# A decoder kernel on one core: where the search's flag is reduced over the partitions

## The chip, the cores and the metric

The kernel runs on one NeuronCore of a Trainium2 chip. The metric is the device time of one execution in microseconds (us). The core's engines work side by side, each through its own queue in order, and wait for one another on semaphores: TensorE (PE; its weight loads are PEld), VectorE (DVE), ScalarE (ACT), GpSimd (POOL) and SyncE (SP), which issues the large DMAs.

## The reference

Three blocks over x (16 x 64 tokens of 512 numbers, so 1024 tokens), each followed by a layernorm. The first is the one that matters here:

```
s = silu(x @ w_gate.T)                     # 1024 x 1376
k = 688                                    # half of 1376
_, idx = top_k(-abs(s), k)                 # the 688 smallest magnitudes of each token
s[idx] = 0
x = layernorm(x + (s * (x @ w_up.T)) @ w_down.T)
```

The second block is attention over a context of 64 positions (16 heads of 8 x 4), the third a base projection with a LoRA that a router picks (2 of 8 experts). The profile's first 290 us are the first block.

## The kernel before, in words

The 1024 tokens are worked in NT = 8 tiles of 128 tokens (a token to a partition). Weights are transposed on the chip first and split into a high and a low part, so that three fast matmuls (L531 to L533, `mm3`) stand for one exact one. Then comes a loop over the tiles in which each engine has its own list in a fixed order.

TensorE, in its loop for t: `gate_up(t+1)`, that is the gate matmuls of tile t+1 (36), the transposes of x for tile t+2 (`x_turn`, L557, 4 matmuls into bank M0), the up matmuls of tile t+1 (36); then `h_turn_down(t)`: 11 transposes of the masked product (L598, in groups of 4, 4 and 3) and 22 matmuls with w_down (L605). The first group of transposes waits for `masked`, the second for `xT_lo` of tile t+2, which VectorE writes. In the last loop `h_turn_down(7)` has a transpose of weights for the next block after each pair of down matmuls (`beside_down`, L544), and six such weight units (`REST[0:R0]`) stand ahead of it.

ScalarE: silu of a tile's gate (L916), its magnitude (L920), and the high part of x (L904).

VectorE, in its loop for t: `search(t+1)`, `sum1(t)`, `apply_mask(t+1)`, `norm1(t)`. The search finds for each token the threshold that keeps 688 magnitudes: four counts over 1376 columns (L1131) with Newton-like steps, then the sixteen largest below the best count's threshold (L1153 to L1157). Between the counts stand `x_lo(t+2)` (L1177) and `product(t+1)` (L1173). It ends with a flag (L1168, semaphore `bad_seen`) that is 1 in a partition whose token the fast search did not settle. If any partition's flag is set, `bisect` must run for the tile. `sum1` adds the residual (L1197) and takes mean and variance (L1190, L1191). `norm1` (L1204) needs the reciprocal root `rstd`, which GpSimd computes.

GpSimd, in its loop for t: the maximum of the flag over the partitions (L448, semaphore `flag_summed`), and then `rstd_` for tile t-1: two instructions on one column (L443, L444) that wait for `v1_done` of VectorE.

`apply_mask` waits for `flag_summed`, reads the one number into a register, branches over `bisect`, and masks the product (L1186). Ahead of the loop stand `search(0)`, `apply_mask(0)` and `biases()` (three copies out of PSUM banks 6 and 7; the x transposes of tile 2 wait for two of them).

Of the kernel before, what the change touches and what calls it, by code (L numbers as in the profile page):

```python
# [5 lines left out]
P = 128  # L6
# [31 lines left out]
def decoder_kernel(nc, x, ctx_in, w_gate, w_up, w_down, wq, bq, wk, bk, wv, bv, interference, amp, wo, bo,  # L38
# [23 lines left out]
    with ExitStack() as stack:  # L62
# [127 lines left out]
        gate_ps = ps[:, 0:3, :].rearrange("p b n -> p (b n)")  # L190
        up_ps = ps[:, 3:6, :].rearrange("p b n -> p (b n)")
        M0, M1 = ps[:, 6, :], ps[:, 7, :]
        score_ps = [ps[:, 0, :], ps[:, 1, :]]
        ptr_ps = [ps[:, 2, :], ps[:, 3, :]]
        av_ps, base_ps = ps[:, 4, :], ps[:, 5, :]
# [206 lines left out]
        def _(pool):  # L402
# [41 lines left out]
                nc.gpsimd.tensor_tensor(rstd[:], veps[:], half[:], ALU.pow).then_inc(sm[stage_r], 1)  # L444

            for t in range(NT):
                pool.wait_ge(sm["bad_seen"], t + 1)
                nc.gpsimd.partition_all_reduce(flag_all[:], flag[:, 2:3], P,  # L448
                                               bass.bass_isa.ReduceOp.max).then_inc(sm["flag_summed"], 1)
                if t >= 1:  # L450
                    rstd_("v1_done", "r1_done", t - 1)

# [55 lines left out]
        def _(pe):  # L508
# [26 lines left out]
            def turn_units(which, first=None):  # L535
                for u in which:
                    n, (mms, _, rows, cols), _, _ = units_all[u]
                    if u == (unit_end[n - 1] if n else 0):
                        pe.wait_ge(stage_sem[slot_no[n]], stage_count[n])
                    bank = bank_of(u)  # L540
                    if any(bank_of(v) == bank for v in range(which[0] if first is None else first, u)):
                        pe.wait_ge(*evac_of(last_in(bank, u)))
                    for cs, lhs, rhs, m in mms:
                        ins = mm(ps[0:m, bank, cs], lhs, rhs, start=True, stop=True,  # L544
                                 is_transpose=None if rhs.tensor is blk[:].tensor else True)
                    ins.then_inc(sm["unit_mm"], 1)

            def x_turn(t):
                pe.wait_ge(sm["x_first" if t == 0 else "x_rest"], 16)
                if t == 1:  # L550
                    pe.wait_ge(sm["xT_lo"], 1)
                if t == 2:
                    pe.wait_ge(sm["bias_done"], 2)
                if t >= 3:
                    pe.wait_ge(sm["y1_done"], t - 2)
                for c in range(KC):
                    ins = nc.tensor.transpose(M0[:, c * P:(c + 1) * P], xs[:, t, c * P:(c + 1) * P], ident[:])  # L557
                ins.then_inc(sm["xT_mm"], 1)

            def gate_up(t, beside=None):  # L560

                pe.wait_ge(sm["xT_lo"], t + 1)
                for w, acc, done, free in ((wg2, gate_ps, "gate_mm", "silu_done"), (wu2, up_ps, "up_mm", "prod_done")):
                    if t >= 1:
                        pe.wait_ge(sm[free], t)
                    for n0 in range(0, I, 512):
                        n1 = min(I, n0 + 512)
                        for c in range(KC):
                            ins = mm3(acc[:, n0:n1], [v[:, c, :] for v in xT2[t % 2]], [v[:, c, n0:n1] for v in w],
                                      c == 0, c == KC - 1)  # L570
                        if beside and done == "gate_mm":
                            if n1 == I:
                                ins.then_inc(sm[done], 1)
                            beside(n0 // 512)
                    if not (beside and done == "gate_mm"):
                        ins.then_inc(sm[done], 1)
                    if done == "gate_mm" and t + 1 < NT:
                        x_turn(t + 1)

            def h_turn_down(t, beside=()):  # L580

# [48 lines left out]
            for t in range(NT):  # L630
                if t + 1 < NT:
                    gate_up(t + 1)
                if t == NT - 1:

                    pe.wait_ge(sm["silu_done"], NT)
                    pe.wait_ge(sm["prod_done"], NT)
                    turn_units(REST[0:R0])
                if t < NT - 1:
                    h_turn_down(t)

# [417 lines left out]
        def _(dve):  # L1058
# [25 lines left out]
            def biases():  # L1084
                dve.wait_ge(sm["bias_mm"], 1)
                V.tensor_copy(bk_f[:], ps[:, 6, 0:2 * KC - 1:2])
                V.tensor_copy(bq_f[:], ps[:, 6, 1:2 * KC:2]).then_inc(sm["bias_done"], 1)
                V.tensor_copy(bv_f[:], ps[:, 7, :]).then_inc(sm["bias_done"], 1)
# [33 lines left out]
            def search(t):  # L1122
                a = mag[t % 2]
                s = msum[:, t % 2:t % 2 + 1]
                dve.wait_ge(sm["mag_done"], t + 1)
                for i, d in enumerate(STEPS):
                    V.tensor_scalar(step[:, i:i + 1], s, -d * SLOPE / I / KEEP_OUT, None, ALU.mult)
                step_(V.tensor_scalar(tcol[:, 0:1], s, GUESS / I, None, ALU.mult))
                for i in range(COUNTS):

                    ins = V.tensor_scalar(junk[:, 0:I], a, tcol[:, i:i + 1], None, ALU.is_lt, ALU.add,  # L1131
                                          accum_out=ccol[:, i:i + 1])
                    if i == 1 and t + 1 < NT:
                        x_lo(t + 1)
                    if i == 2:
                        product(t)
                    if i < COUNTS - 1:

                        ins = V.scalar_tensor_tensor(tpre[:], step[:, i:i + 1], -float(AIM), tcol[:, i:i + 1],
                                                     ALU.mult, ALU.add)  # L1140
                    step_(ins)
                    if i < COUNTS - 1:
                        step_(V.scalar_tensor_tensor(tcol[:, i + 1:i + 2], ccol[:, i:i + 1], step[:, i:i + 1], tpre[:],
                                                     ALU.mult, ALU.add))

                step_(V.tensor_scalar(okc[:], ccol[:], float(KEEP_OUT) + 0.5, None, ALU.is_lt))
                V.tensor_tensor(okt[:], okc[:], tcol[:], ALU.mult)
                step_(V.tensor_tensor(okc[:], okc[:], ccol[:], ALU.mult))
                V.tensor_reduce(lo[:, 0:1], okt[:], AX.X, ALU.max)
                step_(V.tensor_reduce(lo[:, 1:2], okc[:], AX.X, ALU.max))  # L1150

                V.tensor_scalar(lo[:, 2:3], lo[:, 1:2], -1.0, float(KEEP_OUT), ALU.mult, ALU.add)
                step_(V.tensor_scalar(cand, a, lo[:, 0:1], -BIG, ALU.is_lt, ALU.mult))  # L1153
                step_(V.tensor_tensor(cand, cand, a, ALU.subtract))  # L1154
                step_(V.max(top[:, 0:8], cand))  # L1155
                step_(V.match_replace(cand, top[:, 0:8], cand, -2 * BIG))  # L1156
                step_(V.max(top[:, 8:16], cand))  # L1157

                j = lo[:, 2:3]
                V.tensor_scalar(flag[:, 0:1], j, float(CANDIDATES) - 0.5, None, ALU.is_gt)  # L1160
                step_(V.scalar_tensor_tensor(pick[:, 0:16], iota16[:, 0:16], j, top[:, 0:16], ALU.is_equal, ALU.mult))
                step_(V.scalar_tensor_tensor(pick2[:, 0:16], iota16[:, 1:17], j, top[:, 0:16], ALU.is_equal, ALU.mult))
                V.tensor_reduce(thr[:, 1:2], pick[:, 0:16], AX.X, ALU.min)
                step_(V.tensor_reduce(flag[:, 1:2], pick2[:, 0:16], AX.X, ALU.min))
                V.tensor_scalar(thr[:, 0:1], thr[:, 1:2], -1.0, None, ALU.mult)

                step_(V.tensor_tensor(flag[:, 1:2], flag[:, 1:2], thr[:, 1:2], ALU.is_equal))
                V.tensor_tensor(flag[:, 2:3], flag[:, 0:1], flag[:, 1:2], ALU.max).then_inc(sm["bad_seen"], 1)  # L1168
# [10 lines left out]

            def apply_mask(t):  # L1180
                dve.wait_ge(sm["flag_summed"], t + 1)
                bad = dve.value_load(flag_all[0:1, 0:1].bitcast(I32), min_val=0, max_val=0x7fffffff)
                with dve.If(bad != 0):
                    bisect(t)
                dve.wait_ge(sm["prod_done"], t + 1)
                V.scalar_tensor_tensor(prod[t % 2], mag[t % 2], thr[:, 0:1], prod[t % 2],  # L1186
                                       ALU.is_ge, ALU.mult).then_inc(sm["masked"], 1)
# [19 lines left out]
            units_lo(dve, GATE_UP)  # L1207
            interference()
            search(0)
            apply_mask(0)  # L1210
            biases()
            for t in range(NT):
                if t + 1 < NT:
                    search(t + 1)
# [275 lines left out]
```

## Time and profile before

| what | value |
|---|---|
| time, median of 3 runs (lowest to highest) | 626.2 us (624.87 to 627.29) |
| the profiled execution's span | 621.1 us |
| what the median has beyond that span | 5.1 us |
| PE busy / DVE busy / ACT busy / POOL busy | 558.1 / 441.7 / 195.9 / 85.0 us |
| chain that ended last, by engine | PE 43%, DVE 36%, issue 13% |
| mean granted TensorE clock | 0.971 |

The profile is one execution. Its times are counted from the span's start; the profile has no time of its own for the execution beyond the span. A busy share is a mean over three blocks that have different limits, so the stretch that a change touches has to be looked at by itself: here 62 to 290 us. "Issue" in the chain is time in which an engine waited for nothing that the profile shows. Clock 1.00 is 2.4 GHz, 0.50 is 1.2 GHz.

### The profile page before, as it was taken

The page shows a single profiled execution, that of the slowest core. Times are in us where ns is not written, and L with a number is a line of the kernel's source. Part 1 is how long each engine was busy: PE and PEld are TensorE (multiplying, and loading weights), DVE is VectorE, ACT ScalarE, POOL GpSimd, SP SyncE. Part 2 cuts the span into 40 slices and gives each one's busy share as a digit, 9 for nine tenths or more (in the row PEclk, how much of TensorE's full clock was granted, in tenths as well). Part 3 has the DMA queues.
Part 4 walks back from the last instruction along what each step waited for, and adds up shares of the span by engine and source line. Part 5 has one row for each costly group of instructions (what it writes and reads, how often), then busy time and mean ns, then how long its engine had stood idle before and what let it go on. Part 6 is the DMA issues. An engine that isn't in the chain of part 4 may idle for free.

```text
span 621.1 us, 8623 instructions
## 1 busy us (share of the span) xinstructions
PE 558.1 (90%) x3080; PEld 448.0 (72%) x3080; DVE 441.7 (71%) x1006; ACT 195.9 (32%) x381; POOL 85.0 (14%) x202
## 2 busy tenths in 40 slices
PE   4987999989899899788998999999999999999954
PEld 4876775848485757556877898887978879787833
DVE  2588769696969696745377667876788767887743
ACT  3442321212120302223334425344343344454401
POOL 6000000000000000002321021210222103140210
PEclk9989999999899999969999999999999999999977
DMA  8925000000000000224010001000000000000000
GB/s 260 341 68 183 1 1 1 0 1 1 0 2 0 2 0 1 91 79 103 35 34 3 1 1 35 18 1 17 2 2 18 2 17 1 18 1 18 0 18 17
DMA packets 15148, 21.63 MB, mean 35 GB/s; under 512 B 4920, under 2 KB 5432, under 8 KB 15104
## 3 DMA queue, kind: packets, MB, share of 16 engines
q1 hardware_dynamic: 14784, 20.53, 10.4%
q0 software_dynamic: 320, 0.53, 0.3%
q8 instruction: 25, 0.41, 0.3%
q14 instruction: 19, 0.16, 0.1%
HBM read 18.96 MB, written 2.10 MB: 34 GB/s over the span
## 4 chain that ended last, share of the span: by engine, by line
PE 43%; DVE 36%; issue 13%; ACT 3%; DMA 3%; POOL 1%; SPq 0%; POOLq 0%; DVEq 0%; ACTq 0%
PE ps L531 7%; PE ps L533 7%; PE ps L532 7%; PE ps L741 6%; DVE work L1131 6%; PE ps L717 4%; PE ps L544 4%; PE ps L727 3%; DVE smax L1231 2%; DVE work L1156 2%; DVE top L1157 2%; DVE top L1155 2%; DVE work L1154 2%; DMA stage<-in_L_attn_w_gate 2%; DVE stats L1190 2%
## 5 line engine op out<-in xcount | busy, mean ns | idle before, releaser
L531 PE MATMUL ps<-wsplit,xsplit 128*128 128x512 f32 (+1 forms) x288 | 117.8, 409 | 5.6 <-DVE xsplit L1448 4.3
L533 PE MATMUL ps<-wsplit,xsplit 128*128 128x512 f32 (+1 forms) x288 | 110.8, 385 | 0.0
L532 PE MATMUL ps<-wsplit,xsplit 128*128 128x512 f32 (+1 forms) x288 | 110.7, 384 | 0.0
L605 PE MATMUL ps<-wdT,work 128*128 128x512 f32 (+1 forms) x176 | 84.5, 629 | 1.8 <-ACT work L904 1.8
L960 ACT ACTIVATE stage<-stage 128x512 f32<-128x512 f32 x64 | 40.4, 631 | 121.2 <-DVE stage L1240 121.0
L531 PEld LDWEIGHTS ps<-wsplit,xsplit 128*128 128x128 f32 x288 | 55.5, 193 | 18.0 <-DVE xsplit L1448 6.0
L904 ACT ACTIVATE work<-ps 128x512 f32<-128x512 f32 (+1 forms) x96 | 50.2, 541 | 55.6 <-PE ps L598 46.6
L717 PE MATMUL ps<-wdT 128*128 128x256 f32 x256 | 66.7, 383 | 0.4 <-POOL wdT L478 0.4
L532 PEld LDWEIGHTS ps<-wsplit,xsplit 128*128 128x128 f32 x288 | 55.7, 193 | 10.4 <-issue 1.4
L533 PEld LDWEIGHTS ps<-wsplit,xsplit 128*128 128x128 f32 x288 | 55.3, 192 | 10.1
L605 PEld LDWEIGHTS ps<-wdT,work 128*128 128x128 f32 (+1 forms) x176 | 33.8, 201 | 39.2 <-issue 35.6
L1131 DVE TENSOR_SCALAR_CACHE_REDUCE work<-work,tcol 128x1376 bf16<-128x1376 f32 x32 | 52.7, 1646 | 1.1
L717 PEld LDWEIGHTS ps<-wdT 128*128 128x128 f32 x256 | 45.3, 190 | 8.0 <-issue 2.9
L1231 DVE TENSOR_REDUCE smax<-ps 128x8 f32<-128x512 f32 x64 | 43.9, 685 | 8.6 <-PE ps L717 8.2
L916 ACT ACTIVATE work<-ps 128x1376 f32<-128x1376 f32 x8 | 10.6, 1320 | 113.9 <-PE ps L533 113.9
L1240 DVE TENSOR_TENSOR stage<-ps,smax 128x512 f32<-128x512 f32 x64 | 44.3, 692 | 2.2
L361 DVE TENSOR_TENSOR wsplit<-ps,wsplit 128x512 fp32r<-128x512 f32 (+1 forms) x44 | 27.4, 657 | 24.3 <-ACT wsplit L354 24.2
L727 PE MATMUL ps<-ident,stage 128*128 128x128 f32 x256 | 39.3, 276 | 3.7 <-ACT stage L960 3.4
L354 ACT ACTIVATE wsplit<-ps 128x512 fp32r<-128x512 f32 (+1 forms) x44 | 24.2, 575 | 51.7 <-PE ps L544 51.4
L531 PE MATMUL ps<-xsplit,wsplit 128*128 128x256 f32 x128 | 37.8, 295 | 2.9 <-DVE xsplit L1356 2.9
L727 PEld LDWEIGHTS ps<-ident,stage 128*128 128x128 f32 x256 | 30.0, 141 | 12.7 <-ACT stage L960 9.6
L443 POOL TENSOR_SCALAR veps<-mv 128x1 f32<-128x1 f32 x24 | 5.5, 230 | 231.2 <-DVE mv L1191 180.3
(155 smaller groups left out, 915.6 us busy)
## 6 DMA issues: line engine op xcount, KB each, us to landing
stage<-in_L_attn_w_gate SPq DMA_DIRECT2D x2, 1024.0 KB, 5.7
work<-in_L_attn_w_up SPq DMA_DIRECT2D x2, 1024.0 KB, 16.2
stage<-in_L_attn_w_down SPq DMA_DIRECT2D x2, 1024.0 KB, 5.1
work<-in_ctx SPq DMA_DIRECT2D x8, 256.0 KB, 2.6
out<-work SPq DMA_DIRECT2D x8, 256.0 KB, 2.0
xs<-in_x SPq DMA_DIRECT2D x1, 1792.0 KB, 16.2
stage<-in_L_xattn_Wk SPq DMA_DIRECT2D x1, 1024.0 KB, 7.0
stage<-in_L_xattn_Wv SPq DMA_DIRECT2D x1, 1024.0 KB
```

The costliest lines, as they stand in the source:

```text
L531: mm(dst, a[1], b[0], start=first, stop=False)
L532: mm(dst, a[0], b[1], start=False, stop=False)
L533: return mm(dst, a[0], b[0], start=False, stop=last)
L605: ins = mm(M0[:, :], hT[0:m, c, :], wdT[0:m, c, :], start=(c == 0), stop=(c == IC - 1))
L717: ins = mm(score_ps[g % 2][:, mp * 256:(mp + 1) * 256], qx[:, c, b, 2 * mp:2 * mp + 2, :], kx[:, c, b, :, :], start=True, stop=True)
L727: ins = nc.tensor.transpose(ptr_ps[g % 2][:, k4 * P:(k4 + 1) * P], pr[g % 2][:, k4 * P:(k4 + 1) * P], ident[:])
L741: ins = mm(av_ps[:, o0:o0 + 2 * W33], pT[g % 2][:, k4 * P:(k4 + 1) * P], vx[u % VXN][:, b, 2 * c + hp, :, :], start=True, stop=True)
L904: cp = lambda o_, i_: nc.scalar.activation(o_, i_, ACT.Copy)
L960: nc.scalar.activation(pr[g % 2], sub[g % 2], ACT.Exp).then_inc(sm["exp_done"], 1)
L1131: ins = V.tensor_scalar(junk[:, 0:I], a, tcol[:, i:i + 1], None, ALU.is_lt, ALU.add, accum_out=ccol[:, i:i + 1])
L1231: V.tensor_reduce(smax[:, g % 2, :], sc, AX.X, ALU.max).then_inc(sm["max_done"], 1)
L1240: V.tensor_tensor(sub[g % 2].rearrange("p (r k) -> p r k", k=S), sc, mb, ALU.subtract).then_inc(sm["sub_done"], 1)
```

## The change

The reduction of the flag over the partitions leaves GpSimd. TensorE multiplies the flag column with a column of -0.5 (`half`, which GpSimd uses as an exponent) into one element of bank 7. VectorE compares that element with -0.25 into the first element of `flag_all`, and reads this into its register as before. TensorE does it for tile t-1 after the gate matmuls and the x transposes of tile t, and for the last tile after the six weight units. `biases()` moves ahead of `apply_mask(0)`.

```diff
+        flag_ps = ps[0:1, 7, 0:1]
...
             for t in range(NT):
-                pool.wait_ge(sm["bad_seen"], t + 1)
-                nc.gpsimd.partition_all_reduce(flag_all[:], flag[:, 2:3], P,
-                                               bass.bass_isa.ReduceOp.max).then_inc(sm["flag_summed"], 1)
                 if t >= 1:
                     rstd_("v1_done", "r1_done", t - 1)
...
+            def flag_sum(t):
+
+                pe.wait_ge(sm["bad_seen"], t + 1)
+                mm(flag_ps, flag[:, 2:3], half[:, :], start=True, stop=True).then_inc(sm["flag_summed"], 1)
...
                     if done == "gate_mm" and t + 1 < NT:
                         x_turn(t + 1)
+                    if done == "gate_mm" and t >= 1:
+                        flag_sum(t - 1)
...
                     turn_units(REST[0:R0])
+                    flag_sum(t)
...
             def apply_mask(t):
                 dve.wait_ge(sm["flag_summed"], t + 1)
+                step_(V.tensor_scalar(flag_all[0:1, :], flag_ps, -0.25, None, ALU.is_lt))
                 bad = dve.value_load(flag_all[0:1, 0:1].bitcast(I32), min_val=0, max_val=0x7fffffff)
...
             search(0)
+            biases()
             apply_mask(0)
-            biases()
```

## Rows read from the trace of the kernel before

**Rows 1.** Waits of DVE, 62 to 262 us: us in total, times, longest.

```profile
DVE xs L1204 <- POOL rstd L444: 27.4, 6, 5.1
```

**Rows 2.** Waits of PE, 62 to 290 us.

```profile
PE ps L598 <- DVE xsplit L1177: 7.3, 5, 2.3
```

**Rows 3.** Chain of waits, 142 to 172.5 us: start us, us, what.

```profile
144.96 0.19 DVE mv L1191
145.15 5.90 issue
```

**Rows 4.** DVE in order of time: start us, us, line, op, tiles, [idle before, releaser].

```profile
65.82 0.28 DVE L1127 TENSOR_SCALAR step<-msum 128x1 f32<-128x1 f32 x3 [3.02 <-ACT work L920]
...
88.21 1.65 DVE L1186 SCALAR_TENSOR_TENSOR work<-work,thr 128x1376 f32<-128x1376 f32 x1 [1.01 <-issue]
...
145.82 1.65 DVE L1186 SCALAR_TENSOR_TENSOR work<-work,thr 128x1376 f32<-128x1376 f32 x1 [0.68 <-issue]
152.02 0.55 DVE L1204 TENSOR_SCALAR xs<-work,mv,rstd 128x512 f32<-128x512 f32 x1 [4.54 <-POOL rstd L444]
...
156.43 0.69 DVE L1177 TENSOR_TENSOR xsplit<-ps,xsplit 128x512 fp32r<-128x512 f32 x1
...
172.15 0.16 DVE L1168 TENSOR_TENSOR flag<-flag 128x1 f32<-128x1 f32 x1
```

**Rows 5.** POOL in order of time, at two places, and one row by line.

```profile
143.72 0.38 POOL L448 PARTITION_ALL_REDUCE flag_all<-flag  x1 [20.46 <-DVE flag L1168]
...
292.41 0.22 POOL L443 TENSOR_SCALAR veps<-mv 128x1 f32<-128x1 f32 x1 [2.24 <-DVE mv L1191]
...
L448 POOLq MODIFY_POOL_CONFIG  x14: 1/11/11, 11.6 to 238.6; - x14
```

**Rows 6.** PE in order of time, 53 to 277 us.

```profile
53.41 1.05 PE L524 MATMUL ps<-bcol,blk 128*128 128x2 f32 x8 [0.78 <-ACT wdT L354]
...
62.95 0.63 PE L557 MATMUL ps<-ident,xs 128*128 128x128 f32 x4
...
70.92 1.03 PE L598 MATMUL ps<-ident,work 128*128 128x128 f32 x8
...
72.69 9.71 PE L605 MATMUL ps<-wdT,work 128*128 128x512 f32 x22
...
89.73 0.60 PE L557 MATMUL ps<-ident,xs 128*128 128x128 f32 x4
...
157.17 0.98 PE L598 MATMUL ps<-ident,work 128*128 128x128 f32 x7 [1.81 <-DVE xsplit L1177]
158.52 11.36 PE L605 MATMUL ps<-wdT,work 128*128 128x512 f32 x22 [0.36 <-ACT work L904]
...
242.42 1.03 PE L598 MATMUL ps<-ident,work 128*128 128x128 f32 x8
...
262.44 1.06 PE L598 MATMUL ps<-ident,work 128*128 128x128 f32 x8 [3.18 <-DVE work L1186]
...
264.25 2.07 PE L605 MATMUL ps<-wdT,work 128*128 128x512 f32 x2
269.25 2.08 PE L544 MATMUL ps<-blk,stage 128*128 128x128 f32 x8 [2.94 <-DVE wsplit L361]
...
274.53 1.02 PE L605 MATMUL ps<-wdT,work 128*128 128x512 f32 x2
...
276.28 1.02 PE L605 MATMUL ps<-wdT,work 128*128 128x512 f32 x2
```

**Rows 7.** Stretches: us, busy us of each engine (count), granted TensorE clock, DMA share, GB/s.

```profile
126.00:130.00 4.00, 1.32 (x10) 0.95 (x9) 3.89 (x7) 1.46 (x4) 0.00 (x0) 1.00 0.00 0
158.50:163.00 4.50, 4.48 (x7) 2.04 (x8) 4.36 (x10) 0.40 (x2) 0.00 (x0) 0.62 0.00 0
...
264.20:274.60 10.40, 7.46 (x22) 4.81 (x22) 4.73 (x8) 1.14 (x3) 0.85 (x2) 0.51 0.03 12
```

**Rows 8.** DMA issues: engine, KB, us from issue to landing.

```profile
stage<-in_L_xattn_Wq SPq DMA_DIRECT2D x1, 1024.0 KB, 7.4
```

## The prediction

> **What bounds the kernel now.** Start with the two lists of waits, taken for 62 to 290 us alone, since only there does the flag play a part. VectorE waits six times, 27.4 us in all, for the reciprocal root of GpSimd [rows 1]. TensorE waits five times, 7.3 us in all, for the low part of x that VectorE writes inside its search [rows 2]. So GpSimd holds VectorE and VectorE holds TensorE. The chain of waits says where GpSimd spends the time: after the variance is there at 145.15 the chain has 5.90 us of "issue", in which nothing shows, before the first of GpSimd's two one-column instructions [rows 3]. GpSimd in order of time gives the cause: that gap comes right after the all-reduce, while at 292.41, where no all-reduce stands ahead, the same instruction starts 0.17 us after the variance, which ended at 292.24 [rows 5]. The loop round this is VectorE's own work from `norm1` to the next variance plus this gap: `norm1` starts at 152.02, the flag is finished at 172.3, and the next round's `norm1` comes 28.8 us after the last. TensorE in order of time shows what it could do: from one x turn to the next 62.95 to 89.73, 26.78 us, in a round in which it waited only 0.25 us for ScalarE [rows 6].
>
> **What the change removes.** The eight all-reduces, with the 14 configuration instructions that belong to their line [rows 5]. With the all-reduce the 5.9 us gap goes, so the root is there about 1.1 us after the variance (0.17, two instructions of 0.2 and 0.6 us, and hand-overs) and is late for nobody. What is late next is the mask's own flag, because it now comes from TensorE's queue.
>
> The Trainium skill speaks here in another sense. The row shows 5.9 us ahead of an ordinary instruction that follows the all-reduce. The page "GPSIMD Engine Reference", section "2.1 Instruction dispatch", says that the first call of a freshly loaded kernel costs about 6 us that no instruction shows. Read to the letter, that price would fall on the all-reduce, whose configuration is issued long before it, and the gap behind it would be something else and could stay; this is the second rival below. The same page's "4.1 Engine selection" sends reductions along the partitions to GpSimd; no row here has a reason for it with one column.
>
> **What it adds on TensorE.** Eight flag matmuls of one column, each two instructions, since fp32 matmuls show as two here. The nearest row is four matmuls with two columns, eight instructions in 1.05 us [rows 6]: 0.26 us of the queue each, and about 0.38 us until the result is written (0.13 apart, 0.25 long). Between 0.13 and 0.6 us is possible. Behind the flag's wait in TensorE's queue stand the up matmuls and the whole `h_turn_down`. It finds the flag ready: `norm1` to the flag takes 172.31 - 152.02 = 20.3 us [rows 4], and the round is some 27, so the wait has about 3 us of cover.
>
> **What it adds on VectorE.** One compare of one element, then the register load and branch that stood there before. Call d the time from the start of the x turn to the start of the mask. x turn 0.40 (four transposes; they show 0.6 with their tails), flag matmul 0.38, hand-over 0.05, compare 0.2 (three one-column operations take 0.28 in [rows 4], and this one reads PSUM), register load and branch 1.0. The last is from the mask's idle time ahead of it, 0.68 and 1.01 in [rows 4], of which I take the longer one, because the load can no longer run under the variance. d = 2.0 us. The low end is 0.4 + 0.25 + 0.1 + 0.68 = 1.4. No row has a register load right behind a write, so the high end is a second such time on top: 3.0. All of VectorE stands behind this wait: mask, `norm1` and the next search.
>
> **The new round.** It is the longer of two loops. TensorE alone: 26.78 + 0.26 = 27.04. The loop through VectorE: d, mask 1.65, `norm1` to the low part of x 4.41 (152.02 to 156.43), from there to the second group of transposes 0.74 (to 157.17), rest of the transposes 1.35 (to 158.52), down and gate at full clock 17.04 (72.69 to 89.73): 25.2 + d = 27.2 [rows 4, 6]. They meet at d = 1.85, so I am on the edge and take 27.2. VectorE's own work is 24.5 us a round (28.8 less the 4.54 us of waiting, plus 0.2) and doesn't bind.
>
> **The sum.** From the first `h_turn_down` (70.92) to the seventh (242.42) are 171.5 us, six rounds [rows 6]. New: 27.04 for the first, which has no `norm1`, and 5 x 27.2 = 136.0; the seventh gate has no x turn behind it, 0.40 less: 162.6. With one flag matmul ahead of the first (0.26) that is 8.6 us gained. It has two parts: the waits of [rows 2], of which up to 0.2 us a round stays, and TensorE's clock. In two of these rounds the down matmuls take 11.36 instead of 9.71 us, with a clock of 0.62 in the stretch (part 1.2 GHz) after a wait of 1.8 us; another wait of over 2 us was not followed by that [rows 6, 7]. With waits of 0.2 I expect none.
>
> The last tile: TensorE takes 16.84 us from 242.42 to the end of the six weight units (262.44 - 3.18) and then waits 3.18 us for the mask. New: 0.38 + 0.05 + 0.2 + 1.0 + 1.65 + 0.14 = 3.4, so 0.2 us lost. Then the part that is easily overlooked: after the mask TensorE stood 2.94 us more, until VectorE had emptied a bank, because that came behind the late `norm1`, and it ran at half clock (0.51) from 264.2 to 274.6 [rows 6, 7]. The work from 264.25 to 274.53 is two down pairs and two weight units, 2 x 1.75 = 3.5 us at full clock (274.53 to 276.28 is one of each). The root is now in time, `norm1` (0.5) and one bank (0.6) fit under transposes and down matmuls (2.7). I leave one slow stretch of the size seen in a round (1.65), since the 3 us wait remains: 10.3 - 3.5 - 1.65 = 5.1 us gained.
>
> Total 8.6 - 0.2 + 5.1 = 13.5 us. From the span 621.1 that gives 607.6; with the 5.1 us outside it, 612.7, which is also the median less 13.5.
>
> **Edits at nothing.** `biases()` ahead of the first mask: VectorE waited 3.02 us for ScalarE at 65.82 [rows 4], and the new first mask ends at about 62.95 + 2.0 + 1.65 = 66.6, 0.8 us past it; `h_turn_down(0)` is due for that mask only at 71. Without that cover the first round grows by 0.8 at most. The query weights (1 MB) must now arrive sooner after the weight units: issued some 4.8 us after the first of them and landed 7.4 later, 12.2 [rows 8], needed at 5.35 + 3.4 + 1.81 + 2 x 1.75 + 0.86 = 14.9, so 2.7 us of cover. The attention, from 290 us on, only moves forward.
>
> **The rivals.**
> First, the round trip is slower than I think: d = 3.0. For it: no row shows a register load right after its write. Against: d needs three hand-overs, none over 0.1 us in this trace. Then a round is 28.2 and the last mask 1 us later: 6 us given back, 618.7, or some 3 more if waits of over 1 us bring the slow clock in two rounds: 622.
> Second, the 5.9 us gap is not the all-reduce's and stays. For it, the letter of the rule above. Against, the start after 0.17 us at 292.41. Then VectorE's own loop keeps 28.8 us, the mask hides in the gap, and the time is 626.4.
> Third, slower: TensorE's wait for the low part of x grows to about 2 us in each round, and each is followed by half clock. This is one mechanism at one place, the second transposes, with d and 1.65 us as its price: the round is 26.85 + d. It decides from about d = 2.5: six rounds of 29.35 less 0.4 are 175.7, so 4.2 us lost against 171.5, which is what the tail then still brings (4.9 less the later mask). At d = 3.5 a round is 30.35, six are 10.2 us longer than before, the tail gives 3.4, and the time is 633. Against: 2.3 us of waiting at 126 to 128.4 kept clock 1.00 [rows 7].
>
> **How the numbers follow.** Forecast 0.73, at 612.7, its own range 609.5 (d under 1.85, no slow stretch in the tail) to 616. Slow round trip 0.12, gap stays 0.07, slow clock each round 0.05; the 0.03 left are for luck of the clock in the attention, of either sign. Range 608.5 to 620.5. Half a per cent, some 3 us, is about what can be told from no change. Faster 0.86, same 0.08, slower 0.06.
>
> **What would show it.** Right: no all-reduce and no configuration rows; the first instruction of the root within 0.3 us of the variance; x turns 27.0 to 27.3 us apart; VectorE's idle ahead of L1186 turned into a wait of some 3 us for TensorE; TensorE's wait for L1177 under 0.5 us; clock 1.00 from 62 to 250 us; the weight unit that was at 269.25 at about 257. Wrong: "issue" of 5.9 us still ahead of L443 (second rival); d over 2.5 by the distance from L557 to L1186 (first); clock under 0.8 at each down stretch (third); TensorE waiting for L1168 at the flag matmul, which would mean that VectorE binds.

## The result and the profile after

The changed kernel takes 606.8 us (median of 4 executions, 606.0 to 608.7) against 626.1 us for the kernel before, measured beside it (624.9 to 627.3). The ratio is 0.971, with a 95% interval of 0.968 to 0.974: 19.3 us less, where 13.5 were forecast. The time lies 1.7 us below the low end of the range on record (608.5).

The profiled execution has a span of 605.4 us and took 607.25 us as a whole. In the changed kernel the lines have moved by some numbers: the flag matmul is L561, the x turn L555, the second transposes L603, down L610, the compare L1188, the mask L1193. The waits of TensorE from 55 to 280 us, which answer to [rows 2]:

```profile
PE ps L603 <- DVE work L1193: 3.2, 1, 3.2
PE ps L529 <- DVE xsplit L1363: 1.7, 1, 1.7
PE ps L603 <- ACT work L910: 1.3, 5, 0.3
```

The wait for the low part of x is no longer in the list. The 3.2 us are the last tile's mask, the 1.7 us stand at the end of block 1. The waits of VectorE from 55 to 255 us, which answer to [rows 1]:

```profile
DVE flag_all L1188 <- PE ps L561: 19.5, 8, 3.7
DVE work L1193 <- issue: 4.7, 4, 1.2
DVE work L1193 <- DVE flag_all L1188: 3.5, 4, 0.9
```

The 27.4 us for the root are gone. VectorE now waits for TensorE, which is the bound. GpSimd in order of time, against [rows 3, 5]:

```profile
115.31 0.22 POOL L444 TENSOR_SCALAR veps<-mv 128x1 f32<-128x1 f32 x1 [26.70 <-DVE mv L1198]
115.61 0.57 POOL L445 TENSOR_TENSOR rstd<-veps,half 128x1 f32<-128x1 f32 x1
```

The variance ended at 115.22, so the root starts 0.09 us after it. VectorE round the fourth tile's mask and at the last one, against [rows 4]:

```profile
144.75 0.15 DVE L1188 TENSOR_SCALAR flag_all<-ps 1x1 f32<-1x1 f32 x1 [2.64 <-PE ps L561]
145.79 1.65 DVE L1193 SCALAR_TENSOR_TENSOR work<-work,thr 128x1376 f32<-128x1376 f32 x1 [0.89 <-DVE flag_all L1188]
147.36 0.54 DVE L1211 TENSOR_SCALAR xs<-work,mv,rstd 128x512 f32<-128x512 f32 x1
151.77 0.69 DVE L1183 TENSOR_TENSOR xsplit<-ps,xsplit 128x512 fp32r<-128x512 f32 x1
...
250.16 0.14 DVE L1188 TENSOR_SCALAR flag_all<-ps 1x1 f32<-1x1 f32 x1 [0.65 <-PE ps L561]
251.48 1.65 DVE L1193 SCALAR_TENSOR_TENSOR work<-work,thr 128x1376 f32<-128x1376 f32 x1 [1.18 <-issue]
```

And TensorE, against [rows 6]: the x turn with its flag matmul, the second transposes and down of that round, the next x turn, and the last tile.

```profile
144.00 0.60 PE L555 MATMUL ps<-ident,xs 128*128 128x128 f32 x4
144.53 0.19 PE L561 MATMUL ps<-half,flag 128*1 128x1 f32 x2
144.65 0.50 PE L529 MATMUL ps<-wsplit,xsplit 128*128 128x512 f32 x1
144.98 0.40 PE L530 MATMUL ps<-wsplit,xsplit 128*128 128x512 f32 x1
...
152.26 1.03 PE L603 MATMUL ps<-ident,work 128*128 128x128 f32 x8
153.54 0.55 PE L603 MATMUL ps<-ident,work 128*128 128x128 f32 x3 [0.25 <-ACT work L910]
154.03 9.71 PE L610 MATMUL ps<-wdT,work 128*128 128x512 f32 x22
171.08 0.60 PE L555 MATMUL ps<-ident,xs 128*128 128x128 f32 x4
...
233.16 1.03 PE L603 MATMUL ps<-ident,work 128*128 128x128 f32 x8
249.93 0.19 PE L561 MATMUL ps<-half,flag 128*1 128x1 f32 x2
253.28 2.22 PE L603 MATMUL ps<-ident,work 128*128 128x128 f32 x11 [3.16 <-DVE work L1193]
255.29 2.03 PE L610 MATMUL ps<-wdT,work 128*128 128x512 f32 x2
257.12 1.19 PE L542 MATMUL ps<-blk,stage 128*128 128x128 f32 x8
259.90 1.02 PE L610 MATMUL ps<-wdT,work 128*128 128x512 f32 x2
```

The round is 171.08 - 144.00 = 27.08 us; the five rounds between x turns are 27.08 to 27.23. Down takes 9.71 us in all of them. Behind the last mask only the end of the transposes and the first down pair are slow (the pair takes 2.03 us where later ones take 1.02), and the weight unit follows without a wait.

Two stretches, 62 to 242 and 242 to 276 us, of before and then of after; the number behind the five busy times is the granted clock, 1.00 being 2.4 GHz:

```profile
62.00:242.00 180.00, 170.70 (x694) 119.87 (x694) 140.23 (x283) 32.03 (x51) 7.36 (x18) 0.98 0.00 1
242.00:276.00 34.00, 27.39 (x124) 17.99 (x123) 24.04 (x44) 8.04 (x16) 1.23 (x3) 0.85 0.15 48
```

```profile
62.00:242.00 180.00, 178.47 (x737) 123.92 (x736) 151.31 (x306) 33.88 (x55) 4.75 (x12) 1.00 0.00 1
242.00:276.00 34.00, 29.36 (x166) 21.07 (x164) 21.78 (x38) 12.87 (x23) 2.59 (x3) 0.95 0.37 120
```

TensorE is busy 178.5 of 180 us at full clock after the change.

### The profile page after: what moved, and what is told of

Same layout as the page of the kernel before. It is cut to its first block, busy times and chain, and to the rows that moved or that the text cites. A ratio compares the mean times of both kernels' runs of the same rounds, so it can differ in the third digit from the quotient of the medians.

```text
span 605.4 us, 8627 instructions
## 1 busy us (share of the span) xinstructions
PE 554.2 (92%) x3096; PEld 445.4 (74%) x3096; DVE 442.3 (73%) x1014; ACT 196.0 (32%) x381; POOL 81.5 (13%) x194
## 4 chain that ended last, share of the span: by engine, by line
PE 74%; DVE 15%; issue 4%; ACT 3%; DMA 3%; POOL 1%; SPq 0%; DVEq 0%; POOLq 0%; ACTq 0%
PE ps L610 13%; PE ps L529 13%; PE ps L531 12%; PE ps L530 12%; PE ps L747 6%; PE ps L723 5%; PE ps L542 4%; PE ps L733 3%; DVE smax L1238 2%; DMA work<-in_L_attn_w_gate 2%; DVE stage L1247 2%; PE ps L603 1%; PE ps L695 1%; PE ps L712 1%; ACT work L910 1%
## 5 line engine op out<-in xcount | busy, mean ns | idle before, releaser
L610 PE MATMUL ps<-wdT,work 128*128 128x512 f32 (+1 forms) x176 | 80.2, 602 | 0.2
L610 PEld LDWEIGHTS ps<-wdT,work 128*128 128x128 f32 (+1 forms) x176 | 32.3, 192 | 35.3 <-issue 33.5
```

What stands on the lines that cost most here:

```text
L610: ins = mm(M0[:, :], hT[0:m, c, :], wdT[0:m, c, :], start=(c == 0), stop=(c == IC - 1))
```

## The experiments

Two questions were open. Does the whole gain hang on the gap behind the all-reduce? And why is the gain 19.3 and not 13.5 us? "Traced" means an execution that left a profile; the others gave a time, a span and a mean clock.

**The kernel before, timed again with its spans.** No edit.

> The kernel before, unchanged, to have spans and clocks of its timed runs beside their times. My forecast took 5.1 us outside the span (626.2 less the profiled 621.1) and the changed kernel has 1.4 to 1.9. Theory A (the profiled execution of before was a quick one, the time outside the span is the same for both): its timed runs have spans of about 624.3 and some 1.8 us outside. Theory B (the all-reduce costs time outside the span): spans near 621 and some 5 us outside. The time is about 626 in both.

Measured: 624.4 us (12 executions, 621.1 to 629.3) against 625.3; ratio 0.9985 (0.9956 to 1.0013). Every execution now came with its span, and the time outside it is 2.0 to 2.1 us. So the 5.1 us that the prediction put outside the span aren't there. The mean granted clock of the executions timed beside it was 0.966, that of the profiled one of before 0.971, and (1 - 0.966) x 624 less (1 - 0.971) x 621 is 3.2 us: the profiled execution was about 3 us quicker than the median, and its clock accounts for that much.

Six further traced executions of before tested whether a traced one is always quicker.

> The kernel before, for one more trace. My sum took two slow-clock stretches in the rounds and one of 10 us in the tail from the one profiled execution, whose clock was 0.971; the mean over 23 other executions is 0.966. Theory (the slow stretches come and go with where a wait of 1.5 to 2.5 us falls, and the profiled execution had few): a trace with a clock near 0.965 shows three or more in the rounds, or longer ones in the tail or ahead of the rounds, and is some 3 us longer. Rival: it is longer by the same clock loss in the attention, which the change doesn't touch.

> The kernel before again. Under chance a clock of 0.966 in half of the looks, under the rival 0.970 or more in all.

The six took 624.4, 623.4, 626.1, 623.4, 623.2 and 626.3 us. Two are no quicker than the median, so it isn't a rule. But all eight traced executions of before have a median of 623.4 us against 625.6 for the 67 others, so a small bias of traced executions isn't excluded. The theory that a longer execution has three or more half-clock stretches in the rounds did not hold: none of the eight traces has more than two. Of the two longest, 626.1 lost 7.1 us by the clock at 20 to 62 us, and 626.3 a little more than most in every part. The rival (clock lost in the attention) can't explain 3 us either: from 276 us on all eight lose 7.5 to 8.5 us.

**The gap put back.** The changed kernel, with an all-reduce on GpSimd whose result nobody reads:

```diff
             for t in range(NT):
+                pool.wait_ge(sm["bad_seen"], t + 1)
+                nc.gpsimd.partition_all_reduce(unused[:, t:t + 1], half[:], P,
+                                               bass.bass_isa.ReduceOp.max).then_inc(sm["unused_done"], 1)
                 if t >= 1:
                     rstd_("v1_done", "r1_done", t - 1)
```

> The changed kernel, and on GpSimd an all-reduce of a constant column at its old place in every tile, whose result nobody reads; the flag still comes from TensorE. Theory (the all-reduce makes the next ordinary GpSimd instruction 5.9 us late, and that is all that held VectorE): the 5.9 us ahead of the root come back, rounds of 28.8 us, norm1 waits for the root, 624 to 626. Rival (the gain came from the flag's new way): stays at 607.

Measured: 626.4 us (12 executions), ratio 1.0022 (0.9994 to 1.0050): the whole gain is gone (624 to 626 were expected). Its chain of waits, and GpSimd in order of time:

```profile
145.64 0.19 DVE mv L1202
145.84 5.82 issue
151.66 0.26 POOL veps L445
```

```profile
144.40 0.38 POOL L450 PARTITION_ALL_REDUCE unused<-half  x1 [20.46 <-DVE flag L1178]
151.66 0.25 POOL L445 TENSOR_SCALAR veps<-mv 128x1 f32<-128x1 f32 x1 [6.87 <-issue]
```

The gap of [rows 3] is back at its old size, behind an all-reduce with no reader. The Trainium skill ("GPSIMD Engine Reference", section "2.1 Instruction dispatch") puts some 6 us on the first call of a freshly loaded kernel. The size agrees; here it falls on the ordinary instruction that follows the all-reduce.

**The other way round: the all-reduce stays, the root leaves GpSimd.** The kernel before, with the reciprocal root of the first norm taken off GpSimd. VectorE writes the variance plus epsilon in its place; the power -0.5 is left out.

```diff
-                if t >= 1:
-                    rstd_("v1_done", "r1_done", t - 1)
...
-            rstd_("v1_done", "r1_done", NT - 1)
...
                 norm_stats(y1, "v1_done")
+                dve.wait_ge(sm["v1_done"], t + 1)
+                V.tensor_scalar(rstd[:], mv[:, 1:2], EPS, None, ALU.add).then_inc(sm["r1_done"], 1)
```

> The kernel before, with its all-reduce, but no ordinary GpSimd instruction behind it in the first block: VectorE writes variance + eps into the root's place in one instruction (this leaves the power -0.5 out, so the norm's scale is not the reference's there). Theory: the all-reduce itself gives the flag in about 1 us, and its only harm is the gap ahead of the root; rounds fall to TensorE's 26.8 us without flag matmuls, the last mask starts about 1.3 us sooner than in the changed kernel, so 604 to 605.5. Rival (the all-reduce occupies GpSimd or delays the flag when it runs back to back): 607 or more. If theory B on the time outside the span holds, 3 us more than these.

Measured: 605.4 us (6 executions), ratio 0.9665 (0.9633 to 0.9698). Two all-reduces, a round apart, in this kernel:

```profile
138.84 0.35 POOL L448 PARTITION_ALL_REDUCE flag_all<-flag  x1 [26.41 <-DVE flag L1165]
165.60 0.35 POOL L448 PARTITION_ALL_REDUCE flag_all<-flag  x1 [26.41 <-DVE flag L1165]
```

They are no longer than before and harm nobody; a round is 26.76 us. What costs is an ordinary instruction behind one, on which the rounds wait. The configuration rows of the all-reduce's line tell the same:

```profile
L448 POOLq MODIFY_POOL_CONFIG  x2: 1/2/4, 11.6 to 11.6; - x2
```

The kernel before has 14 of them [rows 5]: this pair, and one pair right behind each of its first six roots (at 94.2, 123.5, ... 238.6 us), some 20 us ahead of the next all-reduce. So GpSimd is configured for the all-reduce anew whenever an ordinary instruction stood between two of them. For the way back to the ordinary instruction no row shows at all; there only the gap stands. What GpSimd does in the gap isn't shown.

**The flag later by 1.6 us.** The changed kernel with one more pass of VectorE between the compare and the register load:

```diff
                 step_(V.tensor_scalar(flag_all[0:1, :], flag_ps, -0.25, None, ALU.is_lt))
+                step_(V.tensor_tensor(cand, mag[t % 2], mag[t % 2], ALU.subtract))
```

> The changed kernel with one VectorE subtraction over 1376 columns (1.6 us, result not used) between the compare and the register load, so d, from the x transposes to the mask, is 3.6 instead of about 1.9. It tests the loop that I had as 25.2 + d against TensorE's own 27.0. The loop right, clock stays: rounds of 28.8 us, TensorE waits 1.7 us for L1177 in each, six rounds give 10 us and the last mask 1.6, so 618. Third rival of the prediction (each such wait is followed by a slow clock): rounds of 30.4, 628. Neither (d hidden): 609.

Measured: 622.7 us (12 executions), ratio 0.9955 (0.9930 to 0.9981), between the two expectations. With d (x turn to mask) at 3.75 us a round is 28.85, at 3.42 it is 28.51, so the round is 25.1 + d, where the prediction had 25.2 + d. The slow clock followed one of the six waits, this one:

```profile
190.83 0.98 PE L603 MATMUL ps<-ident,work 128*128 128x128 f32 x7 [1.58 <-DVE xsplit L1183]
192.17 11.41 PE L610 MATMUL ps<-wdT,work 128*128 128x512 f32 x22 [0.36 <-ACT work L910]
...
269.84 2.67 PE L603 MATMUL ps<-ident,work 128*128 128x128 f32 x11 [5.65 <-DVE work L1194]
```

Another wait, of 1.63 us, was followed by full clock. The third rival's mechanism is real, but it is not the rule at this size. The last mask's wait grew from 3.2 to 5.65 us, more than the pass itself.

**The changed kernel again, twice, as a control.**

> The changed kernel, unchanged, as the control on the same chip for the others of this set. 605.5 to 607.5, spans 1.8 us less, mean clock 0.98 against 0.966 for the kernel before. If the clock explains what my sum missed, the product of span and mean clock falls by less than the span does; with 0.98 and 0.966 on 605 and 623 us that is 593 against 602, so some 9 us of the gain are work or waiting at full clock and 9 are clock.

> The changed kernel again, as the control for the version below, and for the question what my sum missed: it gave 606.8 and 608.7 us on two occasions, 19.3 and 17.2 less than the kernel before. 606 to 609, mean clock 0.978 to 0.983.

Measured: 608.7 and 608.4 us, ratios 0.9721 (0.9687 to 0.9755) and 0.9708 (0.9681 to 0.9736), so 17.2 and 18.1 us less than the executions of before beside them. The first lies above what was expected of it (605.5 to 607.5): the 606.8 of the result was a quick set. Outside the span are 1.8 to 1.9 us. For the first, the mean clock is 0.979 against 0.965 of before. Span times clock, roughly the time that the same execution would have had at full clock, is 594.5 against 601.9. By this estimate about 7.4 of some 17 us are time saved at full clock, and the other 9.5 are clock.

**Without the flag.** The changed kernel without flag matmul, compare, register load and branch; the mask waits for the search alone, and the second search for failed rows is left out.

```diff
-                    if done == "gate_mm" and t >= 1:
-                        flag_sum(t - 1)
...
-                dve.wait_ge(sm["flag_summed"], t + 1)
-                step_(V.tensor_scalar(flag_all[0:1, :], flag_ps, -0.25, None, ALU.is_lt))
-                bad = dve.value_load(flag_all[0:1, 0:1].bitcast(I32), min_val=0, max_val=0x7fffffff)
-                with dve.If(bad != 0):
-                    bisect(t)
+                dve.wait_ge(sm["bad_seen"], t + 1)
```

> The changed kernel without the flag's whole way: no flag matmul, no compare, no register load, no branch (this leaves the fallback search out). It prices what the new way still costs. Theory: rounds of 26.8 instead of 27.15 us (2 us in six), the last mask some 2.3 us sooner, and with a wait of about 1 us instead of 3.2 ahead of it perhaps no slow clock behind it (1 us): 601.5 to 603. Rival (the new way is hidden everywhere): as the control, 606 to 607.

Measured: 603.2 us, ratio 0.9651 (0.9615 to 0.9687); a round is 26.75 us. The last mask and the first down pair behind it:

```profile
247.48 1.06 PE L601 MATMUL ps<-ident,work 128*128 128x128 f32 x8 [1.17 <-DVE work L1186]
...
249.29 1.12 PE L608 MATMUL ps<-wdT,work 128*128 128x512 f32 x2
```

The wait is 2 us shorter and no half clock follows. What the flag still costs is 608.7 - 603.2 = 5.4 us. The traces put 2.5 us of it in the rounds, 2.1 at the last mask, and 1.2 (first profile of the changed kernel) or 1.65 (the control's) in the slow stretch behind it, a little more than the medians differ by.

Most of the 2.5 us has its place at the step from the x turn to the up matmuls, here without the flag matmul:

```profile
141.69 0.60 PE L555 MATMUL ps<-ident,xs 128*128 128x128 f32 x4
142.36 0.39 PE L530 MATMUL ps<-wsplit,xsplit 128*128 128x512 f32 x1
```

From the x turn to the second up matmul it is 0.67 us here, and 0.98 us (144.00 to 144.98) with the flag matmul between: 0.31 of the 0.33 us by which a round is longer. The flag's own weight load shows part of the reason, because it starts late:

```profile
144.53 0.09 PEld L561 LDWEIGHTS ps<-half,flag 128*1 128x1 f32 x2 [0.17 <-issue]
```

So one column costs TensorE about 0.3 us here, not the 0.12 us between its start and the next matmul's. Seven times 0.31 are 2.2 us; the rest is that the two rounds with d at 2.1 are 0.11 and 0.15 us longer.

**The last tile rearranged.** The last flag matmul goes ahead of two of the six weight units, and the last mask ahead of the sums of the tile before:

```diff
-                    turn_units(REST[0:R0])
+                    turn_units(REST[0:4])
                     flag_sum(t)
+                    turn_units(REST[4:R0])
...
-                    sum1(t)
+                    if t + 1 < NT - 1:
+                        sum1(t)
                     apply_mask(t + 1)
+                    if t + 1 == NT - 1:
+                        sum1(t)
```

> The changed kernel with two edits in the last tile only: TensorE's last flag matmul stands after four of the six weight units instead of after all six, and VectorE applies the last mask ahead of the residual sum of the tile before instead of behind it. Theory: the flag is ready at about 247.8 and TensorE passes there at 248.1, so the mask starts at 249.7 instead of 251.5 and TensorE's wait ahead of the last transposes falls from 3.2 to about 1.4 us: 1.8 us gained, and 1 more if the slow clock behind the wait stays out: 604 to 605. Rival (the wait's end is set by VectorE's search, not by the order): no change, 606 to 607.

Measured: 607.2 us, ratio 0.9702 (0.9666 to 0.9738). The mechanism came as expected: the wait fell to 1.18 us (1.4 expected) with no half clock behind it. But a small wait for VectorE took its place:

```profile
254.61 1.86 PE L603 MATMUL ps<-ident,work 128*128 128x128 f32 x11 [1.18 <-DVE work L1194]
256.52 1.12 PE L610 MATMUL ps<-wdT,work 128*128 128x512 f32 x2
258.21 1.16 PE L542 MATMUL ps<-blk,stage 128*128 128x128 f32 x8 [0.56 <-DVE wsplit L362]
```

The time expected was missed by some 2.7 us, and the 1.5 us below the control lie within the scatter (605.5 to 609.9): no gain is shown.

**The best version that does the whole work.** To the edit above it adds the low part of x one count earlier, and two units' low parts ahead of the last `norm1`:

```diff
-                    if i == 1 and t + 1 < NT:
+                    if i == 0 and t + 1 < NT:
                         x_lo(t + 1)
...
                         sum1(t)
+                        units_lo(dve, REST[0:2])
                     norm1(t)
...
-            units_lo(dve, REST[0:R0])
+            units_lo(dve, REST[2:R0])
```

> The tail edits of k5 (flag matmul after four weight units, last mask ahead of the last sum) and two more: VectorE writes the low part of x after its first count instead of after the second, so the loop over VectorE has 2 us of room, and it empties the first two weight banks ahead of the last norm1, which in k5 held TensorE 0.56 us. Theory: rounds at TensorE's own 27.05 us also where the register load is the slow kind (0.15 in half of them, 0.5 in all), 0.56 more in the tail, and k5's 1.5 to 1.8: 605.5 to 606.5, some 2.5 under the control. Rival: within 0.7 us of k5's 607.2, since the control's waits were hidden.

Measured: 606.3 us (6 executions, 602.0 to 607.4), ratio 0.9667 (0.9633 to 0.9702), 2.1 us below the 608.4 (606.9 to 610.0) of the changed kernel beside it, where 2.5 were expected. The two sets overlap and the difference is a third of a per cent, so the trace is the better evidence. Its waits of TensorE from 55 to 280 us, and the stretch 62 to 276:

```profile
PE ps L603 <- ACT work L911: 1.8, 7, 0.3
PE ps L529 <- DVE xsplit L1368: 1.7, 1, 1.7
PE ps L603 <- DVE work L1194: 1.2, 1, 1.2
```

```profile
62.00:276.00 214.00, 209.26 (x923) 147.40 (x922) 174.50 (x345) 46.54 (x78) 7.48 (x16) 1.00 0.08 20
```

No slow clock is left in block 1 and a round is 27.05 to 27.08 us, TensorE's own.

## Why the prediction was right and where it failed

**The gap and its cause: right, and shown.** It goes with the all-reduce and comes back with an unused one, and it harms only where an ordinary instruction follows. The second rival (the gap stays) fell.

**d = 2.0 us: right.** It is 1.78 or 1.79 in three rounds and 2.07 to 2.12 in the others. The parts were off in both directions: the flag matmul started 0.53 us after the x turn, not 0.40, and its result was in use 0.22 us after its start, not 0.38; the register load and branch took 0.88 or about 1.2 us against 1.0. What the flag matmul costs TensorE's queue is 0.31 us, against 0.26. The first rival (d = 3) fell.

**The round: right.** 27.08 to 27.23 against 27.04 to 27.2: TensorE's own 27.08 where d is 1.8, and 25.1 + d where d is 2.1 and with the flag late. From the first x turn to the seventh second turn it is 233.16 - 62.61 = 170.55 us, where [rows 6] have 179.47: 8.9 gained against 8.6.

**The tail: right within 0.5 us.** The last mask's wait is 3.16 where 3.4 was forecast, one slow stretch is left as assumed, and from the seventh second turn to the down pair of [rows 6] at 274.53 (now at 259.90) it is 26.74 us against 32.11: 5.4 gained, forecast 5.1 - 0.2.

**The step that failed is the last of the sum.** It reads: "From the span 621.1 that gives 607.6; with the 5.1 us outside it, 612.7, which is also the median less 13.5." The 5.1 us were one execution's span taken from another set's median, as if they were a fixed cost outside the span. Measured, 2.07 us lie outside it before and 1.85 after. The other 3 us were inside the spans of the timed executions: clock that they lost and the profiled one didn't. The forecast time is 5.9 us too high, as follows: 5.1 - 1.85 = 3.25 outside the span, 2.2 inside it (607.6 against 605.4), and 0.46 by which this profiled execution of after was above its median.

Leaving the 5.1 us out and taking 13.5 from the median doesn't mend it: the prediction itself notes that this gives 612.7 too. Put as a gain, the miss is 19.3 less 13.5. Between the two profiled executions the gain is 15.7 us, 2.2 more than forecast. The other 3.6 are the 3 us by which the profiled execution of before was quicker than its median, the 0.46 of after, and 0.2 outside the span. That the median of before lost 3 us more in the waits that the change removes is not shown, as the next paragraphs say.

And part of the 19.3 is luck. The 16 executions of the changed kernel together have a median of 608.4 us, 17.2 below the 625.6 of the 67 of before, and only 0.1 us below the range. The traced executions alone (eight and three) have medians of 623.4 and 610.0, 13.4 apart, which is what was forecast from a trace. Which executions are compared thus moves the gain by as much as the miss.

The 2.2 inside the span: 0.34 that the first x turn came earlier (62.61 for 62.95), 0.32 in the rounds, 0.47 in the tail, and 1.07 in the last 20 us. There TensorE's runs between waits are at half clock for a shorter part in this execution, which is luck: the change touches nothing there. Where [rows 6] belong, and in after, the stretches that answer to each other are:

```profile
609.00:614.00 5.00, 4.84 (x16) 3.63 (x15) 2.44 (x14) 0.39 (x2) 0.00 (x0) 0.66 0.00 0
```

```profile
594.00:598.30 4.30, 4.05 (x16) 2.92 (x15) 2.44 (x14) 0.40 (x2) 0.00 (x0) 0.85 0.00 0
```

The same 16 matmuls, 0.7 us quicker at clock 0.85 than at 0.66.

**Where the clock's share of the gain lies.** Summing (1 - granted clock) over time in 62 to 276 us, eight traces of before lose 5.1 to 9.2 us, 7.5 in the mean. Three of the changed kernel lose 1.7 each, the best version 0. The profile of before lost 8.5 us there, more than the mean, so nothing shows that a median execution lost its further 3 us in this block. The executions of both kernels also differ at 20 to 62 us (1.7 to 7.1 us lost), where the change has no part. Why the timed executions of before have a lower mean clock than most traced ones stays open, since they left no trace: among the traces the early stretch makes 626.1 and the controls' two longer, but 626.3 lost only 2.8 us there and 9.2 in block 1.

**The third rival (slow clock each round):** its place and price are right and its frequency is wrong. Six waits of 1.1 to 1.6 us, one slow stretch.

## What to carry to other kernels

An ordinary GpSimd instruction behind a partition all-reduce starts late here: 5.8 to 6.4 us after its input in the rounds, 7.4 and 8.9 at the last tile. If anybody waits for it, move the reduction (here to a matmul with one output, 17 to 19 us gained) or move that instruction (20 us, in a kernel that leaves the power out). Median less span of another execution is no fixed cost. Read the terms of a sum from several traced executions where they can be had: the clock's share alone varied from 5.1 to 9.2 us over eight of them in block 1. A loop with a wait on VectorE at its closing edge is best costed as a constant plus d: it held to 0.1 us over d from 2.1 to 3.75, and below that the other engine's own round stands.

## What the runs showed of the hardware

- The all-reduce itself is harmless: 0.35 us shown in the kernel without a root behind it, and rounds of 26.76 us there. At its first tile VectorE stood 1.68 us between flag and mask, register load and branch (0.7 to 1.0 us elsewhere) included, so the result was in use after about 1 us (an estimate).
- A matmul with one output column makes the round 0.33 us longer (27.08 against 26.75), and 0.31 us of that stand between the x turn and the second up matmul, where it lies.
- A register load and branch right behind the write of its value took 0.88 to 0.89 us in four tiles and 1.16 to 1.22 in the other four; with an older value [rows 4] have 0.68 and 1.01.
- In all traces, no wait of TensorE for the low part of x up to 1.36 us was followed by half clock. Of the 27 such waits from 1.39 to 2.58 us, 16 were (1.39, 1.58, 1.89, 2.10, 2.58 among them) and 11 not (1.39, 1.58, 1.87, 2.10, 2.32). So within this band the length of the wait alone doesn't decide. A slow stretch in the rounds cost about 1.7 us.
